# A decoder layer's first block with its squares on VectorE, an own semaphore for the temperature, early identity transposes and a new order on all queues

**Trace summary.** How to read it: one execution, slowest core, us unless ns; L and a number is a source line. 1 busy time by engine, 2 the same in 40 slices (tenths; PEclk the granted TensorE clock), 3 DMA queues, 4 the chain that set the end, 5 groups by cost and what they waited for, 6 DMA issues and landing times.

```text
span 431.4 us, 7120 instructions
## 1 busy us (share of the span) xinstructions
PE 413.6 (96%) x2601; PEld 354.9 (82%) x2601; DVE 259.5 (60%) x660; ACT 239.1 (55%) x400; POOL 177.9 (41%) x161
## 2 busy tenths in 40 slices
PE   2988999999999999999999999999999999999996
PEld 1856569778888788988898899898898998989996
DVE  4777788878799868876576357333324432433333
ACT  3786994799478986789536353232234334233321
POOL 1141624154814525152817431642273464254353
PEclk9999999999999999999999999999999999999999
DMA  7805013002200020011002000010020021021202
GB/s 259 280 2 170 1 47 135 16 24 74 68 33 2 0 99 1 2 35 40 2 26 73 2 0 2 3 71 0 2 71 3 2 80 45 0 74 51 96 0 74
DMA packets 11666, 21.20 MB, mean 49 GB/s; under 512 B 1264, under 2 KB 6128, under 8 KB 11632
## 3 DMA queue, kind: packets, MB, share of 16 engines
q1 hardware_dynamic: 11344, 20.75, 14.9%
q10 hardware_dynamic: 288, 0.01, 0.0%
HBM read 18.65 MB, written 2.10 MB: 48 GB/s over the span
## 4 chain that ended last, share of the span: by engine, by line
PE 86%; ACT 5%; DVE 5%; issue 2%; DMA 1%; POOLq 0%; DVEq 0%; POOL 0%; ACTq 0%
PE bank L1130 70%; PE bank L1122 7%; PE bank L1181 2%; PE bank L1143 2%; PE bank L1290 2%; DVE xc L1660 2%; PE bank L1272 1%; DMA temp<-temperature 1%; PE bank L1302 1%; ACT sig L647 1%; DVE xc L1657 1%; ACT a L656 1%; DVE x1t_lo L1631 0%; ACT L656 0%; ACT x3t L625 0%
## 5 line engine op out<-in xcount | busy, mean ns | idle before, releaser
L1130 PE MATMUL bank<-x3t_parts,w_hi 128*128 128x512 f32 (+1 forms) x640 | 167.3, 350 | 0.5 <-ACT keys L688 0.4
L435 POOL TENSOR_TENSOR h_lo<-h_raw,h_hi 128x512 fp32r<-128x512 f32 x64 | 82.4, 1296 | 145.2 <-ACT h_hi L765 145.2
L1130 PEld LDWEIGHTS bank<-x3t_parts,w_hi 128*128 128x128 f32 x640 | 110.2, 189 | 15.7 <-issue 2.0
L1130 PE MATMUL bank<-x3t_parts,w_lo 128*128 128x512 f32 (+1 forms) x320 | 111.1, 347 | 0.0
L1800 DVE TENSOR_TENSOR h_raw<-bank,h_raw 128x512 f32<-128x512 f32 x64 | 43.9, 689 | 96.8 <-ACT h_raw L761 79.7
L761 ACT ACTIVATE h_raw<-bank 128x512 f32<-128x512 f32 x64 | 38.2, 598 | 94.5 <-PE bank L1130 94.3
L1130 PE MATMUL bank<-w_hi,h_hi 128*128 128x256 f32 x256 | 73.7, 288 | 0.1
L1130 PE MATMUL bank<-w_hi,h_lo 128*128 128x256 f32 x256 | 72.2, 282 | 0.0
L1130 PE MATMUL bank<-w_lo,h_hi 128*128 128x256 f32 x256 | 71.8, 280 | 0.0
L1811 DVE SCALAR_TENSOR_TENSOR x_all<-bank,combine,x_all 128x256 f32<-128x256 f32 x128 | 55.1, 478 | 24.1 <-PE bank L1130 23.8
L1130 PEld LDWEIGHTS bank<-x3t_parts,w_lo 128*128 128x128 f32 x320 | 60.6, 189 | 7.8
(11 more groups left out here) (145 smaller groups left out, 602.1 us busy)
## 6 DMA issues: line engine op xcount, KB each, us to landing
w_raw<-w_experts SPq DMA_DIRECT2D x14, 512.0 KB, 3.5
w_raw<-w_experts SPq DMA_DIRECT2D x14, 256.0 KB, 2.8
out<-x_all SPq DMA_DIRECT2D x8, 256.0 KB, 3.3
x_all<-x SPq DMA_DIRECT2D x1, 1792.0 KB, 11.5
ctx_in<-ctx_t SPq DMA_DIRECT2D x3, 512.0 KB, 4.7
h_raw<-ctx_t SPq DMA_DIRECT2D x2, 512.0 KB, 6.1
ctx_in<-ctx_t SPq DMA_DIRECT2D x3, 256.0 KB, 3.2
w_raw<-w_xy SPq DMA_DIRECT2D x2, 256.0 KB, 4.0
```

Source lines behind the costliest of these rows:

```text
L435: pool.tensor_tensor(hidden(h_lo, n, f), hidden(h_raw, n, f), hidden(h_hi, n, f).bitcast(F32), ALU.subtract).then_inc(hlo_done.sem, 1)
L1130: last = pe.matmul(dst, p(k), q(k), start=(n == 0), stop=(n == 3 * C - 1))
```

**Timings so far.**

- median of three runs: 433.15 us
- the profiled execution's own time: 433.11 us
- its span: 431.4 us
- TensorE (PE) busy: 413.6 us, 96%
- VectorE (DVE) busy: 259.5 us, 60%
- ScalarE (ACT) busy: 239.1 us, 55%
- GpSimd (POOL) busy: 177.9 us, 41%
- the chain that ended last, by engine: PE 86%, ACT 5%, DVE 5%, issue 2%, DMA 1%

**Reference program.**

```python
x = x + attn(layernorm(x))     # xy = x W_xy; conv over 4 steps; two block-diagonal gates;
                               # a = exp(-8 * sigmoid(gate_a) * softplus(a_param))
                               # h = scan(a, xc * sigmoid(gate_x) * sqrt(1 - a*a))
                               # out = (gelu(y) * h) W_resid^T
x = x + xattn(layernorm(x))    # softmax(q k^T / 16) v over context and own rows, then w_o
x = x + ffn(layernorm(x))      # sum over 8 experts of weight_e * (silu(x Wg) * (x Wu)) Wd
                               # weights from sigmoid(x Wr / temperature)
```

**Patch.** The list of steps of every engine is put in a new order. Block 0's two squares of the decay move from ScalarE to VectorE. The temperature's transfer has its own semaphore, and its half inverse is taken later. Block 0's second x tile is loaded on ScalarE's queue. TensorE transposes the identity 20 times before the first transposes and 6 times behind them, into a bank that nothing reads then. `gelu` waits for y first and not last.

```diff
+        s_temp = sem("temperature_in")
+        s_half = sem("half_inverse_done")
...
-            for t in range(TILES[0]):
-                sp_eng.dma_start(x_all[:, t, :], x_tiles[:, t, :]).then_inc(s_x0[t], 16)
+            sp_eng.dma_start(x_all[:, 0, :], x_tiles[:, 0, :]).then_inc(s_x0[0], 16)
...
             act.dma_start(vec[:], channel_vecs).then_inc(s_vec, 16)
-            act.dma_start(temp[:], temperature.partition_broadcast(P)).then_inc(s_vec, 16)
+            for t in range(1, TILES[0]):
+                act.dma_start(x_all[:, t, :], x_tiles[:, t, :]).then_inc(s_x0[t], 16)
+            act.dma_start(temp[:], temperature.partition_broadcast(P)).then_inc(s_temp, 16)
...
             def gelu(b, c):
                 w = WIDTH[b]
+                act.wait_ge(y_done.sem, y_done.at(b, c + 1))
                 if b > 0:
                     act.wait_ge(scan_step.sem, scan_step.at(b - 1, 3 * c + 3))
                 act.wait_ge(sqrt_done.sem, sqrt_done.at(b, c + 1))
-                act.wait_ge(y_done.sem, y_done.at(b, c + 1))
...
-            take_kctx(0, 0)
+            for c in range(2):
+                take_kctx(0, c)
             for c in range(2):
                 sigmoid(0, 0, c)
-            take_kctx(0, 1)
+            take_fold(0)
             for c in range(2):
                 sigmoid(0, 1, c)
             for c in range(2):
                 decay_of(0, c)
             for c in range(2):
                 tanh_of(0, c)
-            for c in range(2):
-                square(0, c)
-            take_fold(0)
...
+            def keep_busy(count):
+
+                pe.wait_ge(s_ident, 2)
+                for n in range(count):
+                    pe.transpose(pS[1][:, 0:P], ident[:], ident[:])
...
+            keep_busy(20)
             t1(0)
+            keep_busy(6)
             for c in range(2):
                 xr(0, c)
-            k_context(0, 0)
-            gates(0, 0)
-            k_context(0, 1)
-            gates(0, 1)
+            for c in range(2):
+                k_context(0, c)
             fold(0)
+            for c in range(2):
+                gates(0, c)
...
-            k_context(2, 0)
             probs_transpose(0)
+            y(1, 0)
             attend(0)
-            k_context(2, 1)
-            y(1, 0)
+            for c in range(2):
+                k_context(2, c)
             k_context(3, 0)
-            y(1, 1)
             t3(0)
             k_context(3, 1)
+            k_context(4, 0)
             router(0)
-            for c in range(2):
-                k_context(4, c)
+            k_context(4, 1)
+            y(1, 1)
...
+            def square(b, c):
+                dve.wait_ge(decay_done.sem, decay_done.at(b, c + 1))
+                dve.tensor_tensor(mult[:, c, 0:WIDTH[b]], a[:, c, 0:WIDTH[b]], a[:, c, 0:WIDTH[b]], ALU.mult)\
+                    .then_inc(square_done.sem, 1)
...
+            def half_inverse_temperature():
+                dve.wait_ge(s_temp, 16)
+                dve.reciprocal(half_inv_temp[:], temp[:]).then_inc(s_half, 1)
+                dve.wait_ge(s_half, 1)
+                dve.tensor_scalar(half_inv_temp[:], half_inv_temp[:], 0.5, None, ALU.mult).then_inc(s_half, 1)
...
             normalize(0, 0)
-            rest_of_w_xy(0)
+            for c in range(2):
+                rest_of_w_xy(c)
             for c in range(2):
                 rest_of_t1(0, c)
             decay_argument()
-            rest_of_w_xy(1)
+            decay_series()
             for c in range(2):
                 conv(0, 0, c)
...
-            decay_series()
             decay_rates()
             ln_statistics(0, 1)
+            rest_of_fold(0)
+            for c in range(2):
+                square(0, c)
             for c in range(2):
                 multiplier_squared(0, c)
             for c in range(2):
                 sequence_starts(0, c)
-            rest_of_fold(0)
+            half_inverse_temperature()
...
             for c in range(2):
+                rest_of_t2(1, c)
+            for c in range(2):
                 conv(2, 1, c)
-            for c in range(2):
-                rest_of_t2(1, c)
```

**Effect.** The kernel needs nearly the same time, 0.47% less.

The changed kernel takes 431.52 us, the median of six runs (431.12 to 431.65), against 433.23 us for six runs of the kernel before (433.03 to 433.76). The ratio is 0.9953 with a 95% interval of 0.9943 to 0.9963, so the kernel is 0.47% faster. The profiled execution of the changed kernel took 431.60 us, its span is 429.9 us.

The account below looks back on a forecast made before the run. TensorE is nearly always busy after 40 us, so gains come only where it still waits. 433.15 - 1.4 (0.3 start + 1.1 ScalarE chain) - 0.5 (near 80 us) gives about 431.3 us, range 429.4 to 433.1.

Parts of the forecast that it names:

- The squares and the fold: Block 0, ScalarE behind the gates: squares to VectorE (0.61 us), folded weights' rounding ahead of last sigmoids (0.48 us); 1.1 us gained.
- The earlier start: First normalization: 0.8 us gained without the temperature's wait, mostly spent on the series; convolution begins 0.3 us earlier.
- The identity transposes: Start of the kernel: they lie ahead of TensorE's first real work and should cost nothing.
- The residual of block 1's second transposes: Near 80 us: this residual, put ahead of the convolution of the second half, gains 0.5 us.
- the new place of block 1's y: Between 40 and 100 us: y's second half behind five context products opens stalls; part of the 434.5 us case.
- strongest way to a slower kernel: Series delays the convolution by its full 1.72 us, stalls open at 40 to 100 us: 434.5 us; slower given 0.13.
- The tail: Expert products at the end: full of TensorE work, so reordering the other engines there changes nothing.

**Why the prediction came out right, and where its steps failed.**

The forecast was 431.3 us with a range of 429.4 to 433.1, and 431.52 us was measured. The total was right, but that is in part luck. Of the 1.9 us that were counted, 1.1 us came as said. The other 0.8 us did not show in the profiled executions, and three effects that were not foreseen, 0.67 us together, stood in for them.

The main cause of the 1.71 us is a shorter path through blocks 0 and 1. ScalarE's chain in block 0 gave 1.09 us, as its two squares went to VectorE and the rounding of the folded weights went ahead of the last sigmoids. One GpSimd step, put ahead of a piece of an expert's residual, gave 0.85 us. Two waits of TensorE that the new order fills gave 0.82 us. A new wait at 104 us takes back 1.00 us. Without the transposes of the identity most of the gain is lost (433.01 us). Two moves alone, the squares and the GpSimd step, on the kernel before, gave 1.53 us (433.44 to 431.91 us).

- **The squares and the fold, 1.1 us: right.** The forecast took as the gain the 0.61 us of the two squares and the 0.48 us of the rounding, both in ScalarE's chain. From block 0's second gates to its residual product the time fell from 11.63 to 10.54 us, and with both steps put back on ScalarE behind the tanh it was 11.63 us again and the kernel took 432.40 us.
- **The earlier start, 0.3 us: failed in the profiled execution.** The forecast let the convolution begin 0.3 us earlier, as the temperature's transfer no longer holds VectorE and the second x tile comes on ScalarE's queue; most of 0.8 us won in the first normalization was to be spent on the series of the decay parameter, which now stands ahead of the convolution. The second x tile landed 3.4 us after its issue, not 2.8, and its statistics began at 4.63 us, not 4.0. The first transposes came 0.64 us earlier (7.42 to 6.78 us), but VectorE now takes both pieces of W_xy's residual ahead of the transposes' residual (6.97 to 8.48 us), which the forecast left out, and the first split product came only 0.28 us earlier (9.57 to 9.29 us). VectorE then had the 1.73 us of the series ahead of the convolution, which began 0.11 us earlier (11.72 to 11.61 us). The first gates now stand behind the fold on TensorE, so the second gates waited for the first sigmoid and began 0.18 us later (16.10 to 16.28 us). In four profiles of variants that kept the changed start the convolution began at 11.29 to 11.70 us, as the series ended, though its input was ready at 10.40 to 10.81 us, and the second gates at 15.68 to 16.09 us. So on the whole the start is even or a few tenths ahead, and the series holds back what it could give.
- **The identity transposes, counted at nothing: failed.** The forecast had them ahead of TensorE's first real work and free. The runs show no cost of theirs, but the kernel needs them. Without them it took 433.01 us, 0.9990 of the kernel before where the whole change has 0.9953, and the second gates began at 18.21 us. The step overlooked that the change also puts the context products and the fold ahead of the gates, so that TensorE's pace in the first 16 us now sets when the gates begin: the eight context products took 3.62 us without the transposes and 1.89 us with them.
- **The residual of block 1's second transposes, 0.5 us near 80 us: failed.** This residual went ahead of a convolution on VectorE, as the chain of waits passed there. The time from block 1's residual product to block 2's second gates (65.80 to 85.50 and 63.27 to 82.92 us) went from 19.70 to 19.65 us. TensorE was busy with other work all the while, so nothing was to be had.
- **Not foreseen, 0.85 us gained.** VectorE's addition of the epsilon to the variance took 1.30 us while GpSimd ran a residual, and 0.17 us after the change, which puts GpSimd's second inverse deviation ahead of the last piece of that residual. With that one GpSimd step put back it took 1.30 us again, and the time from block 0's residual product to block 1's first gates went from 11.15 to 12.01 us.
- **Not foreseen, 0.82 us gained.** The forecast feared that the new place of block 1's y (one branch of the recurrent layer), its second half behind five context products, would open stalls between 40 and 100 us. By the new order it stands behind six, and it did the opposite there: the first half of y fills the wait for the copy of the probabilities, and the second half stands where TensorE had waited for the last keys. With TensorE's old order in this stretch, waits of 0.56 and 0.36 us came back and the kernel took 432.05 us.
- **Not foreseen, 1.00 us lost.** Block 2's context values were put behind its y and gelu, and TensorE waits 1.44 us for their copies at 103.8 us. With the values put first again that wait was gone and the kernel took 429.96 us. The forecast's strongest way to a slower kernel, 434.5 us by the series ahead of the convolution and by new stalls, named the right kinds of cost, but the stall came in another block, and no sum from measured times led to the 434.5 us.
- **The tail: right.** From block 3's residual product to the end it was 272.51 us before and 272.59 us after.
- **Not tested.** The moved wait of gelu, the separate semaphore and the x tile's queue were not run alone, nor were the identity transposes on the kernel before. The end of the square root and the start of gelu's table load lie 0.02 us apart before and after (23.86 and 23.88, 22.95 and 22.97 us), so the moved wait shows no effect there.

**What to carry to other kernels.**

When TensorE is the bound, cut both traces at steps that occur in both orders and compare the stretches: a total that moves 0.4% can be the sum of gains of 2.8 us and a loss of 1 us, and the loss can be taken back. A VectorE step that is much longer than its like is worth a look at what GpSimd does at that moment. A reorder that puts more TensorE work ahead of the first chain of waits should be judged together with TensorE's pace at that time.

**What the runs showed of the hardware.**

- VectorE's addition of the epsilon, a `tensor_scalar` on 128x2 numbers, took 0.17 us when no further GpSimd piece followed and 1.30 us when it began within about 0.01 us of the start of a GpSimd `tensor_tensor` of 1.27 us, the last of three pieces. It ended with that piece, in the kernel before (32.78 and 32.76 us) and with the GpSimd step put back behind the piece (31.28 and 31.25 us). The Trainium skill, SBUF — State Buffer, section Who interferes with whom, says that VectorE and GpSimd share one pair of ports as an exclusive lock. These two traces agree: the instruction ended within 0.03 us of the piece each time, as if it had waited for the whole of it. A third case lies in the changed kernel: a `tensor_scalar` on 128x2 numbers that took 0.17 us before began at 16.41 us, 0.13 us into a GpSimd `tensor_tensor`, took 0.63 us and ended at 17.04 us, that piece at 17.01 us.
- TensorE's matmuls over 256 columns came one per 0.21 us at first and one per 0.117 us later, while the profile's granted clock reads 1.00 in both stretches of the changed kernel; worked out, 256 columns in 0.213 us are 1.2 per ns and in 0.117 us 2.2 per ns, near the two levels of 1.2 and 2.4 GHz. The same kernel start, with 20 transposes of the identity from 1.6 us on, had the faster pace at its first split product in four profiles and only at 10.9 us in a fifth; in three profiles without these transposes the first split product had the slower pace. The Trainium skill, TensorE: Matmul & The Clock Gate, Part 1, says that one kernel can begin with a different number of slow matmuls from run to run; these profiles agree. Without the transposes ten runs of the changed kernel spread over 1.86 us (432.25 to 434.11), with them six runs spread over 0.53 us. The kernel before, which has neither the transposes nor the new order, spread over 0.73 us in six runs, so the wide spread goes with the new order at the slower pace; that the pace causes it is not shown.
